# Graph attention with residual norm on eight cores: both groups' Gram products side by side, with doubled buffers

## The chip, the cores and the metric

The kernel runs on the 8 cores of one Trainium2 chip. Each core takes 16 of the 128 graphs and works alone; the weights are the same for all. The time is device time in microseconds of the slowest core, the median over several executions.

## The reference

x holds 128 graphs of 64 nodes with 512 features; adj is one 64 x 64 mask for all of them. With L, G, V and O the four 512 x 512 weights, for each graph:

```python
z_l, z_g, v = x @ L.T, x @ G.T, x @ V.T
zn  = z_l / max(norm(z_l), EPS)
A_l = max(zn @ zn.T, 0) * not_eye
d2  = max(sq + sq.T - 2 * z_g @ z_g.T, 0)      # sq = squared norms of the rows of z_g
A_g = exp(-d2 / (2 * sigma**2)) * not_eye
K   = w * rownorm(A_l * adj) + (1 - w) * rownorm(A_g * adj)   # w = sigmoid(gate_logit)
x   = layernorm(x + K @ v @ O.T)
```

## The kernel before

A core's 1024 rows are two groups (g = 0, 1) of 512, each of four tiles of 128 rows (two graphs). Wide products are made in split form: an operand is stored as a rounded part (hi) and a remainder (lo), and three products hi x hi, hi x lo, lo x hi are added in PSUM. ScalarE makes the hi parts and evicts PSUM, VectorE makes the lo parts.

Every engine's program is written out by hand, in order, with semaphores between them; nothing is scheduled automatically. TensorE's order (L554 to L580) is: a warm-up; the transposed projections z of group 0 on L and G (z_first, z_job), z(1, L, 0), the Gram block of group 0 (grams, L549: 128 products of 64 columns), the remaining seven z jobs of group 1 (84 products of 512 columns), c_job(0), the Gram block of group 1, c_job(1) to c_job(3), where c = V.T @ O.T is the product of two weights (12 products each); then the v jobs (x @ c, 12 products a tile), with the outputs K @ v between them: out_pair(0,0) and out_pair(0,2) behind v(1,0), out_pair(1,0) behind v(1,2), then v(1,3) in two halves among out(1,2) and out(1,3), and last_out_job with last_v. Four PSUM banks form a ring; a job that takes a bank waits until ScalarE (hi) and, for c, VectorE (lo) have read what lay there. v(0,0) reads c chunk by chunk and waits before each chunk for its lo part (L495).

A Gram block starts a chain that ends in kT_own, the transposed attention of a group. On VectorE: squared_norms (L812, L815), cosines (L804, L806); on GpSimd: norms (L319 to L332), with the inverse norms in cols; on SP: spread_cols (L256, L263), which stores cols to DRAM and reads it back broadcast over the partitions; on VectorE: distances (L821 to L828); on ScalarE: exps (L623); on VectorE: gravity and factors (L835 to L853); on SP: spread_factors (L270, L276), the same round trip for the row factors; on VectorE: direct_kT (L861, L865), which multiplies and adds. SP holds its queue for each store before it issues the loads (L257, L271). The chain's tiles (diag, lang0, dist, expd, att, att_T, cols, spread, factor and others) exist once, so group 1 waits in several places until group 0 has read them (L258, L272, L323, L619, L801, L849).

VectorE's order around it: squared_norms(0), cosines(0), distances(0), gravity(0), factors(0), c_part(0), direct_kT(0), squared_norms(1), cosines(1), c_part(1) to c_part(3), distances(1), gravity(1), factors(1), direct_kT(1), then for each tile of group 0 statistics (L879) and aggregate (L893), with last_kT_part (L872) behind tile 1; then v_part(1,2) (L776) and group 1's statistics. ScalarE's: z_parts, exps(0) ahead of the last four of them, c_part(0), seed_first_three (L637, which puts the residual rows into the banks of the first outputs), c_part(1) to c_part(3), exps(1), the v_parts (L596) with seeds among them, last_kT_part (L630), which waits for the kT of both groups, and behind it normalise(0,0) (L680), seed(1,2), v_part(1,1), normalise(0,1), seed(1,3,0), v_part(1,2), normalise(0,2), normalise(0,3), and so on to the end. GpSimd, behind norms(0) and norms(1): gather_last_kT (L340), which waits for the kT of both groups, then the variances and inverse roots of the normalisation (L349 to L362) in the order of the tiles.

Of the kernel before, what the change touches and what calls it, by code (L numbers as in the profile page):

```python
# [13 lines left out]
P = 128  # L14
# [4 lines left out]
def adj_resnorm(nc, x, xT, wT_lang, wT_grav, w_v, wT_o, adj, adj_T, gate_logit, log_sigma, out):  # L19
# [30 lines left out]
    with ExitStack() as ctx:  # L50
# [54 lines left out]
        diag = sb("diag", [P, TILES, 2, N])  # L105
        lang0 = sb("lang0", [P, TILES, N])
        dist = sb("dist", [P, TILES, N])
        expd = sb("expd", [P, TILES, N])
        att = sb("att", [P, TILES, 2, N])
        att_T = sb("att_T", [P, TILES, 2, N])  # L110
        norm2 = sb("norm2", [P, TILES, 2])
        cols = sb("cols", [P, TILES, 2])
        spread = sb("spread", [P, N, TILES, 2])
        clamped = sb("clamped", [P, TILES])
        exp_bias = sb("exp_bias", [P, TILES])
        rowsum = sb("rowsum", [P, TILES, 2])
        norm = sb("norm", [P, TILES])
        least_sum = sb("least_sum", [P, TILES, 2])
        deg = sb("deg", [P, TILES, 2])
        deg_r = sb("deg_r", [P, TILES, 2])  # L120
        factor = sb("factor", [P, TILES, 2])
        factor_spread = sb("factor_spread", [P, N, TILES, 2])
# [7 lines left out]
        spread_by_tile = spread[:, :, :, :].rearrange("p m t w -> p t w m")  # L130
# [47 lines left out]
        factor_loaded = sem("factor_loaded")  # L178
        lang_T_ready = sem("lang_T_ready")
# [43 lines left out]
        def _(sp):  # L223
# [29 lines left out]
            def spread_cols(g):  # L253

                sp.wait_ge(cols_ready, g * 3 + 3)
                sp.dma_start(cols_dram[g], cols[:, :, :].rearrange("p t w -> p (t w)")).then_inc(cols_stored, 16)  # L256
                sp.wait_ge(cols_stored, g * 16 + 16)  # L257
                if g > 0:  # L258
                    sp.wait_ge(dist_ready, g)
                    sp.wait_ge(lang_ready, g)  # L260
                for a in range(2):
                    rows_a = slice(a * N, (a + 1) * N)
                    sp.dma_start(spread[rows_a, :, :, :].rearrange("p m t w -> p (m t w)"),  # L263
                                 cols_dram[g, rows_a, :].rearrange("m c -> (m c)").partition_broadcast(N)
                                 ).then_inc(spread_loaded, 16)

            def spread_factors(g):

                sp.wait_ge(factor_ready, g * 2 + 2)
                sp.dma_start(factor_dram[g], factor[:, :, :].rearrange("p t w -> p (t w)")).then_inc(factor_stored, 16)  # L270
                sp.wait_ge(factor_stored, g * 16 + 16)  # L271
                if g > 0:  # L272
                    sp.wait_ge(scaled_T_ready, g)
                for a in range(2):
                    rows_a = slice(a * N, (a + 1) * N)
                    sp.dma_start(factor_spread[rows_a, :, :, :].rearrange("p n t w -> p (n t w)"),  # L276
# [3 lines left out]
            for g in range(GROUPS):  # L280
                spread_cols(g)
                spread_factors(g)
# [12 lines left out]
        def _(pool):  # L295
# [5 lines left out]
            pool.memset(least_sum[:, :, :], EPS_DEG).then_inc(consts, 1)  # L301
# [3 lines left out]
            pool.wait_ge(consts, 9)  # L305
# [4 lines left out]
            pool.wait_ge(consts, 11)  # L310
# [5 lines left out]
            def norms(g):  # L316

                pool.wait_ge(diag_ready, g * 2 + 2)
                pool.tensor_tensor(exp_bias[:, :], norm2[:, :, GRAV], exponent_scale[:, :],  # L319
                                   ALU.mult).then_inc(cols_ready, 1)  # L320
                pool.tensor_scalar(clamped[:, :], norm2[:, :, LANG], EPS_DEG * EPS_DEG, None,
                                   ALU.max).then_inc(clamp_ready, 1)
# [3 lines left out]
                pool.tensor_copy(cols[:, :, GRAV], norm2[:, :, GRAV]).then_inc(cols_ready, 1)  # L326
                pool.wait_ge(clamp_ready, g + 1)
                pool.tensor_tensor(cols[:, :, LANG], clamped[:, :], minus_half[:, :],
                                   ALU.pow).then_inc(cols_ready, 1)
                pool.tensor_tensor(norm[:, :], clamped[:, :], plus_half[:, :], ALU.pow).then_inc(norm_ready, 1)  # L330
                pool.wait_ge(norm_ready, g * 2 + 1)
                pool.tensor_tensor(least_sum[:, :, LANG], norm[:, :], least_sum[:, :, GRAV],  # L332
# [48 lines left out]
        def _(pe):  # L381
# [201 lines left out]
        def _(act):  # L583
# [32 lines left out]
            def exps(g):  # L616
                act.wait_ge(cols_ready, g * 3 + 3)
                act.wait_ge(dist_ready, g + 1)
                if g > 0:  # L619
                    act.wait_ge(grav_T_ready, g)  # L620
                    act.wait_ge(grav_ready, g)
                for t in range(TILES):
                    act.activation(expd[:, t, :], dist[:, t, :], ACT.Exp, bias=exp_bias[:, t:t + 1],  # L623
                                   scale=scal[:, 7:8]).then_inc(exp_ready, 1)
# [34 lines left out]
            def add_eps_to_last():  # L659

                i = GROUPS * TILES - 1
                act.wait_ge(consts, 10)
# [93 lines left out]
        def _(dve):  # L756
# [40 lines left out]
            def cosines(g):  # L797
# [6 lines left out]
                dve.scalar_tensor_tensor(out=lang0[:, :, :], in0=gram[g][:, :, LANG, :], scalar=0.0,  # L804
                                         in1=over_tiles(mask), op0=ALU.max, op1=ALU.mult).then_inc(lang0_ready, 1)
                dve.scalar_tensor_tensor(out=att_T[:, :, LANG, :], in0=gram[g][:, :, LANG, :], scalar=0.0,  # L806
                                         in1=over_tiles(mask_T), op0=ALU.max, op1=ALU.mult).then_inc(lang_T_ready, 1)

            def squared_norms(g):

                dve.wait_ge(gram_filled, g + 1)
                dve.tensor_tensor(flat(diag[:, :, :, :]), flat(gram[g][:, :, :, :]), ident_over_tiles(),  # L812
                                  ALU.mult).then_inc(diag_ready, 1)
                dve.wait_ge(diag_ready, g * 2 + 1)
                dve.tensor_reduce(norm2[:, :, :], diag[:, :, :, :], AX_X, ALU.add).then_inc(diag_ready, 1)  # L815

            def distances(g):
# [3 lines left out]
                dve.scalar_tensor_tensor(out=dist[:, :, :], in0=gram[g][:, :, GRAV, :], scalar=-2.0,  # L821
                                         in1=spread_by_tile[:, :, GRAV, :], op0=ALU.mult,
                                         op1=ALU.add).then_inc(dist_ready, 1)
                dve.wait_ge(lang0_ready, g + 1)
                dve.tensor_tensor(att[:, :, LANG, :], lang0[:, :, :], spread_by_tile[:, :, LANG, :],
                                  ALU.mult).then_inc(lang_ready, 1)
                dve.wait_ge(lang_T_ready, g * 2 + 1)
                dve.tensor_tensor(att_T[:, :, LANG, :], att_T[:, :, LANG, :],  # L828
                                  cols[:, :, LANG:LANG + 1].to_broadcast([P, TILES, N]),
                                  ALU.mult).then_inc(lang_T_ready, 1)  # L830

            def gravity(g):

                dve.wait_ge(exp_ready, g * TILES + TILES)
                dve.scalar_tensor_tensor(out=att[:, :, GRAV, :], in0=expd[:, :, :], scalar=1.0,  # L835
                                         in1=over_tiles(mask), op0=ALU.min, op1=ALU.mult).then_inc(grav_ready, 1)
                dve.scalar_tensor_tensor(out=att_T[:, :, GRAV, :], in0=expd[:, :, :], scalar=1.0,
                                         in1=over_tiles(mask_T), op0=ALU.min, op1=ALU.mult).then_inc(grav_T_ready, 1)

            def factors(g):  # L840
# [3 lines left out]
                dve.tensor_reduce(rowsum[:, :, :], att[:, :, :, :], AX_X, ALU.add).then_inc(sums_ready, 1)  # L844
                dve.wait_ge(norm_ready, g * 2 + 2)
                dve.wait_ge(sums_ready, g * 2 + 1)
                dve.tensor_tensor(deg[:, :, :], rowsum[:, :, :], least_sum[:, :, :], ALU.max).then_inc(sums_ready, 1)
# [3 lines left out]
                dve.reciprocal(deg_r[:, :, :], deg[:, :, :]).then_inc(factor_ready, 1)  # L851
                dve.wait_ge(factor_ready, g * 2 + 1)
                dve.tensor_tensor(factor[:, :, :], deg_r[:, :, :], w_pair[:, :, :],  # L853
# [174 lines left out]
```

## Time and profile before

| | us |
|---|---|
| median of 3 timed runs | 103.64 |
| lowest and highest of them | 102.63, 104.26 |
| profiled execution, its own time | 103.03 |
| its span, slowest core (core 5) | 101.3 |
| spans of the 8 cores | 100.2 to 101.3 |

The profile is of the slowest core of one execution; its times count from the start of the span. Matmuls overlap: a product's duration is longer than the distance from one start to the next, and the distance tells the rate.

### The profile page before, as it was taken

The numbers are of one execution on the slowest core, as the hardware profiler recorded it, in microseconds if no ns is written. First come the engines' busy times: TensorE is split into PE (matmuls) and PEld (weight loads), VectorE is DVE, ScalarE is ACT, GpSimd is POOL, SyncE is SP. The second block draws the span as 40 slices with busy tenths as digits, with TensorE's granted clock in tenths as the row PEclk, the third lists the DMA queues.
The fourth block names the chain that finished last, engine by engine and source line by source line (L and its number), as shares of the span: only waits on it lengthen the run. The fifth ranks groups of instructions, "written<-read, shape, count | busy, mean of one in ns | idle before, by whom it ended". The sixth has DMA issues, their size and how long they took to land.

```text
span 101.3 us, 2009 instructions; the slowest of 8 cores (100.2 to 101.3 us)
## 1 busy us (share of the span) xinstructions
PE 95.1 (94%) x660; PEld 78.2 (77%) x660; DVE 44.8 (44%) x100; ACT 43.5 (43%) x83; POOL 16.0 (16%) x54
## 2 busy tenths in 40 slices
PE   5999999999999999999999999999999999999900
PEld 5988888888888988888888898888888865858800
DVE  1072799045544880046100168223660067708860
ACT  2533244788766202245222430222742244777670
POOL 5000002000002028000000002800000013642830
PEclk9999999999999999999999999999999999999996
DMA  0898999999999000200030000020001200143164
GB/s 4 223 230 249 304 304 303 291 286 286 244 274 333 30 0 2 80 23 6 2 103 1 0 6 0 2 83 20 0 0 28 83 0 0 40 170 147 73 238 170
DMA packets 7930, 11.74 MB, mean 116 GB/s; under 512 B 1904, under 2 KB 2672, under 8 KB 7920
## 3 DMA queue, kind: packets, MB, share of 16 engines
q1 hardware_dynamic: 7488, 11.23, 37.2%
q10 hardware_dynamic: 432, 0.39, 1.3%
q8 instruction: 5, 0.08, 0.3%
q14 instruction: 5, 0.04, 0.1%
HBM read 9.50 MB, written 2.11 MB: 115 GB/s over the span
## 4 chain that ended last, share of the span: by engine, by line
PE 89%; DVE 2%; ACT 2%; issue 1%; POOL 1%; POOLq 1%; DVEq 0%; ACTq 0%
PE ring L415 22%; PE ring L497 19%; PE ring L398 11%; PE ring L434 9%; PE gram L549 8%; PE gram L415 5%; PE gram L409 4%; PE aux L415 3%; PE spare_bank L415 3%; PE ring L463 3%; PE gram L525 1%; PE gram L405 1%; PE aux L525 1%; ACT stage L680 1%; DVE stats L879 1%
## 5 line engine op out<-in xcount | busy, mean ns | idle before, releaser
L596 ACT ACTIVATE zT<-ring 128x512 f32<-128x512 f32 x12 | 7.2, 597 | 17.7 <-PE ring L415 16.0
L497 PE MATMUL ring<-w_hi,hT_hi 128*128 128x512 f32 (+1 forms) x36 | 13.4, 371 | 0.0
L497 PE MATMUL ring<-w_lo,hT_hi 128*128 128x512 f32 (+1 forms) x36 | 13.2, 365 | 0.0
L497 PE MATMUL ring<-w_hi,hT_lo 128*128 128x512 f32 (+1 forms) x36 | 13.1, 365 | 0.0
L780 DVE TENSOR_TENSOR w_lo<-stage,w_hi 128x512 fp32r<-128x512 f32 x16 | 10.5, 690 | 5.1 <-ACT w_hi L588 5.0
L415 PE MATMUL ring<-hT_hi,w_hi 128*128 128x512 f32 x32 | 12.6, 392 | 0.0
L415 PE MATMUL ring<-hT_hi,w_lo 128*128 128x512 f32 x32 | 12.5, 389 | 0.0
L415 PE MATMUL ring<-hT_lo,w_hi 128*128 128x512 f32 x32 | 12.5, 389 | 0.0
L776 DVE TENSOR_TENSOR w_lo<-ring,w_hi 128x512 fp32r<-128x512 f32 (+1 forms) x6 | 3.9, 648 | 17.4 <-ACT w_hi L596 17.4
L497 PEld LDWEIGHTS ring<-w_hi,hT_hi 128*128 128x128 f32 x36 | 6.8, 188 | 2.7 <-issue 1.6
L596 ACT ACTIVATE w_hi<-ring 128x512 fp32r<-128x512 f32 (+1 forms) x6 | 3.4, 563 | 12.1 <-PE ring L398 11.1
L588 ACT ACTIVATE w_hi<-stage 128x512 fp32r<-128x512 f32 x12 | 7.1, 625 | 3.2 <-DMA stage<-wT_grav 3.2
L549 PEld LDWEIGHTS gram<-zT 128*64 128x64 f32 x256 | 7.6, 138 | 0.7 <-issue 0.7
L549 PE MATMUL gram<-zT 128*64 128x64 f32 x256 | 7.9, 223 | 0.0
L497 PEld LDWEIGHTS ring<-w_hi,hT_lo 128*128 128x128 f32 x36 | 6.8, 188 | 1.1
L497 PEld LDWEIGHTS ring<-w_lo,hT_hi 128*128 128x128 f32 x36 | 6.8, 188 | 1.1
L787 DVE TENSOR_TENSOR hT_lo<-stage,hT_hi 128x512 fp32r<-128x512 f32 x8 | 5.3, 688 | 4.7 <-ACT hT_hi L592 4.7
L415 PEld LDWEIGHTS ring<-hT_hi,w_hi 128*128 128x128 f32 x32 | 6.0, 188 | 1.3
L415 PEld LDWEIGHTS ring<-hT_hi,w_lo 128*128 128x128 f32 x32 | 6.0, 188 | 1.3
L415 PEld LDWEIGHTS ring<-hT_lo,w_hi 128*128 128x128 f32 x32 | 6.0, 188 | 1.2
L596 ACT ACTIVATE stage<-ring 128x512 f32<-128x512 f32 x6 | 3.6, 592 | 6.5 <-PE ring L497 6.5
L398 PE MATMUL ring<-w_hi 128*128 128x512 f32 x16 | 6.3, 396 | 0.0
(151 smaller groups left out, 162.8 us busy)
## 6 DMA issues: line engine op xcount, KB each, us to landing
stage<-x SPq DMA_DIRECT2D x2, 1024.0 KB, 10.3
stage<-xT SPq DMA_DIRECT2D x7, 256.0 KB, 8.9
out<-stage SPq DMA_DIRECT2D x7, 256.0 KB, 2.0
stage<-wT_grav SPq DMA_DIRECT2D x4, 256.0 KB, 8.7
stage<-w_v SPq DMA_DIRECT2D x4, 256.0 KB, 5.7
stage<-wT_o SPq DMA_DIRECT2D x4, 256.0 KB, 8.0
stage<-wT_lang SPq DMA_DIRECT2D x3, 256.0 KB, 8.0
spread<-cols_dram SPq DMA_DIRECT2D x4, 128.0 KB, 2.8
```

The costliest lines, as they stand in the source:

```text
L398: last = pe.matmul(psum, a, b, start=(n == 1), stop=(n == 3 * len(pairs)))
L409: pe.matmul(gram_banks[0][:, 0:2 * P], rows_[:, 0:P], rows_, start=True, stop=True)
L415: last = pe.matmul(bank(("z", g, w, j)), a[w][:, c, j * P:(j + 1) * P], b[g][:, c, :], start=(c == 0 and n == 0), stop=(c == DC - 1 and n ...
L434: pe.matmul(bank(("z", g, w, j))[:, cols_], a[w][:, c, j * P:(j + 1) * P], b[g][:, c, cols_], start=start, stop=False, skip_group_check=j ...
L463: last = pe.matmul(bank(("z", g, w, j)), a[w][:, c, j * P:(j + 1) * P], b[g][:, c, :], start=False, stop=(n == 2), skip_group_check=j < DC ...
L497: last = pe.matmul(bank(name), a[g][:, c, tile], b[:, c, cols_], start=(c == 0 and n == 0), stop=(c == DC - 1 and n == 2))
L549: last = pe.matmul(gram[g][a * N:(a + 1) * N, t, w, :], zT[g][w][:, c, graph], zT[g][w][:, c, graph], start=(w == LANG and t == 0 and c == 0),
L588: act.activation(w_hi[w][:, c, :], stage[W_SLOT[w]][:, c, :], ACT.Copy).then_inc(w_hi_ready[w], 1)
L596: act.activation(dst, bank(name), ACT.Copy).then_inc(hi_written, 1)
L776: dve.tensor_tensor(dst, bank(name), hi_part.bitcast(F32), ALU.subtract).then_inc(lo_written, 1)
L780: dve.tensor_tensor(w_lo[w][:, c, :], stage[W_SLOT[w]][:, c, :], w_hi[w][:, c, :].bitcast(F32), ALU.subtract).then_inc(w_lo_ready[w], 1)
L787: dve.tensor_tensor(hT_lo[g][:, c, :], stage[XT_SLOT[g]][:, c, :], hT_hi[g][:, c, :].bitcast(F32), ALU.subtract).then_inc(h_lo_ready[g], 1)
```

## The change

Gram block 0 moves behind the z jobs of group 1, directly ahead of Gram block 1, and both stand ahead of c_job(0). All tiles of the chain from diag to factor_spread exist twice, one for each group (a second memset of least_sum raises the counts of consts by one), and the waits of group 1 on group 0's tiles go away. SP issues both groups' spread_cols ahead of both spread_factors. VectorE and ScalarE get new orders; the first write of att_T has a semaphore of its own (lang_T0_ready). The renamings (cols to cols[g] and the like) are left out below.

```diff
-        diag = sb("diag", [P, TILES, 2, N])
+        diag = [sb(f"diag{g}", [P, TILES, 2, N]) for g in range(GROUPS)]
...
             def spread_cols(g):
                 sp.wait_ge(cols_stored, g * 16 + 16)
-                if g > 0:
-                    sp.wait_ge(dist_ready, g)
-                    sp.wait_ge(lang_ready, g)
...
             def spread_factors(g):
                 sp.wait_ge(factor_stored, g * 16 + 16)
-                if g > 0:
-                    sp.wait_ge(scaled_T_ready, g)
...
             for g in range(GROUPS):
                 spread_cols(g)
+            for g in range(GROUPS):
                 spread_factors(g)
...
-            pool.memset(least_sum[:, :, :], EPS_DEG).then_inc(consts, 1)
+            for g in range(GROUPS):
+                pool.memset(least_sum[g][:, :, :], EPS_DEG).then_inc(consts, 1)
...
             def norms(g):
-                if g > 0:
-                    pool.wait_ge(cols_stored, g * 16)
-                    pool.wait_ge(lang_T_ready, g * 2)
...
                 z_job(0, GRAV, j)
-            z_job(1, LANG, 0)
+            for w in (LANG, GRAV):
+                for j in range(DC):
+                    z_job(1, w, j)
             grams(0)
-            for j in range(1, DC):
-                z_job(1, LANG, j)
-            for j in range(DC):
-                z_job(1, GRAV, j)
-            c_job(0)
             grams(1)
-            for i in range(1, DC):
+            for i in range(DC):
                 c_job(i)
...
             def exps(g):
-                if g > 0:
-                    act.wait_ge(grav_T_ready, g)
-                    act.wait_ge(grav_ready, g)
...
             z_part(1, LANG, 3)
-            exps(0)
             for j in range(DC):
                 z_part(1, GRAV, j)
             c_part(0)
+            c_part(1)
+            exps(0)
             seed_first_three()
-            c_part(1)
             c_part(2)
             c_part(3)
             exps(1)
...
             def cosines(g):
                 if g == 0:
                     dve.wait_ge(mask_ready, 2)
-                else:
-                    dve.wait_ge(lang_ready, g)
-                    dve.wait_ge(kT_ready, g)
...
             def factors(g):
-                if g > 0:
-                    dve.wait_ge(factor_stored, 16)
...
             squared_norms(0)
             cosines(0)
+            squared_norms(1)
+            cosines(1)
+            c_part(0)
             distances(0)
+            c_part(1)
             gravity(0)
             factors(0)
-            c_part(0)
-            direct_kT(0)
-            squared_norms(1)
-            cosines(1)
-            c_part(1)
+            distances(1)
             c_part(2)
             c_part(3)
-            distances(1)
             gravity(1)
             factors(1)
-            direct_kT(1)
+            direct_kT(0)
             for t in range(TILES):
+                if t == 1:
+                    direct_kT(1)
                 statistics(0, t)
                 aggregate(0, t)
                 if t == 1:
```

## Rows read from the trace of the kernel before

**Rows 1.** The page: busy time, share of the span and instructions of each engine
```profile
PE 95.1 (94%) x660; PEld 78.2 (77%) x660; DVE 44.8 (44%) x100; ACT 43.5 (43%) x83; POOL 16.0 (16%) x54
```

**Rows 2.** The chain that ended last, in order of time: start us, us, what
```profile
31.12 3.88 PE gram L549 x128
35.01 19.27 PE ring L415 x84
...
60.87 8.38 PE ring L398 x36
69.26 13.60 PE ring L497 x60
...
90.49 0.61 ACT w_hi L596
...
91.19 0.28 DVE w_lo L776
...
95.68 0.70 PE aux L537 x4
```

**Rows 3.** Timeline of VectorE: start us, us, engine, line, operation, out<-in [idle before]
```profile
35.62 0.69 DVE L812 TENSOR_TENSOR diag<-gram,ident_own 128x512 f32<-128x512 f32 x1
...
44.30 0.65 DVE L821 SCALAR_TENSOR_TENSOR dist<-gram,spread 128x256 f32<-128x256 f32 x1 [6.54 <-DMA spread<-cols_dram]
...
45.42 0.45 DVE L828 TENSOR_TENSOR att_T<-att_T,cols 128x256 f32<-128x256 f32 x1
...
70.06 0.69 DVE L776 TENSOR_TENSOR w_lo<-ring,w_hi 128x512 fp32r<-128x512 f32 x1 [2.03 <-ACT w_hi L596]
...
73.03 0.43 DVE L835 SCALAR_TENSOR_TENSOR att<-expd,mask 128x256 f32<-128x256 f32 x1 [0.84 <-ACT expd L623]
...
75.14 0.17 DVE L853 TENSOR_TENSOR factor<-deg_r,w_pair 128x8 f32<-128x8 f32 x1
81.13 1.16 DVE L861 TENSOR_TENSOR att_T<-att_T,factor_spread 128x512 f32<-128x512 f32 x1 [5.82 <-DMA factor_spread<-factor_dram]
82.40 0.43 DVE L865 TENSOR_TENSOR kT_own<-att_T 128x256 f32<-128x256 f32 x1
83.98 0.70 DVE L879 BATCH_NORM_STATS2 stats<-gram 128x6 f32<-128x512 f32 x1 [1.15 <-PE spare_bank L525]
...
84.88 0.70 DVE L879 BATCH_NORM_STATS2 stats<-spare_bank 128x6 f32<-128x512 f32 x1
```

**Rows 4.** Timeline of SP's queue, group 0's cols
```profile
39.10 0.33 SPq L256 DMA_DIRECT2D cols_dram<-cols  x1
40.59 1.08 SPq L263 DMA_DIRECT2D spread<-cols_dram  x2
```

**Rows 5.** Timeline of ScalarE
```profile
45.04 1.44 ACT L623 ACTIVATE expd<-dist,exp_bias,scal 128x64 f32<-128x64 f32 x4 [0.96 <-DVE dist L821]
...
86.65 0.78 ACT L680 ACTIVATE stage<-gram,shift,rstd 128x512 f32<-128x512 f32 x1 [1.79 <-POOL shift L362]
...
88.11 0.58 ACT L596 ACTIVATE stage<-ring 128x512 f32<-128x512 f32 x1
...
89.51 0.39 ACT L637 ACTIVATE spare_bank<-stage 128x256 f32<-128x256 f32 x1
```

**Rows 6.** Timeline of TensorE: products (PE) and weight loads (PEld)
```profile
70.45 0.39 PE L497 MATMUL ring<-w_hi,hT_hi 128*128 128x512 f32 x1
...
90.33 1.09 PE L525 MATMUL ring<-stage,kT_own 64*64 64x512 f32 x8
...
95.65 0.52 PEld L537 LDWEIGHTS aux<-last_v,last_kT 128*128 128x128 f32 x4 [0.34 <-issue]
```

**Rows 7.** Timeline of GpSimd
```profile
82.96 0.52 POOL L340 COPY last_kT<-kT_own 64x64 f32<-64x64 f32 x2 [17.26 <-DVE kT_own L865]
85.11 0.19 POOL L349 TENSOR_TENSOR var_eps<-moments,ln_eps 128x1 f32<-128x1 f32 x1 [1.63 <-DVE moments L893]
...
86.79 0.19 POOL L349 TENSOR_TENSOR var_eps<-moments,ln_eps 128x1 f32<-128x1 f32 x1 [0.23 <-issue]
```

More of the change, by code:

```diff
@@ L103, in adj_resnorm @@
         table_probe = sb("table_probe", [P, 1])
-        diag = sb("diag", [P, TILES, 2, N])
[L106 to L122, printed above, removed]
+        diag = [sb(f"diag{g}", [P, TILES, 2, N]) for g in range(GROUPS)]
+        lang0 = [sb(f"lang0{g}", [P, TILES, N]) for g in range(GROUPS)]
+        dist = [sb(f"dist{g}", [P, TILES, N]) for g in range(GROUPS)]
+        expd = [sb(f"expd{g}", [P, TILES, N]) for g in range(GROUPS)]
+        att = [sb(f"att{g}", [P, TILES, 2, N]) for g in range(GROUPS)]
+        att_T = [sb(f"att_T{g}", [P, TILES, 2, N]) for g in range(GROUPS)]
+        norm2 = [sb(f"norm2{g}", [P, TILES, 2]) for g in range(GROUPS)]
+        cols = [sb(f"cols{g}", [P, TILES, 2]) for g in range(GROUPS)]
+        spread = [sb(f"spread{g}", [P, N, TILES, 2]) for g in range(GROUPS)]
+        clamped = [sb(f"clamped{g}", [P, TILES]) for g in range(GROUPS)]
+        exp_bias = [sb(f"exp_bias{g}", [P, TILES]) for g in range(GROUPS)]
+        rowsum = [sb(f"rowsum{g}", [P, TILES, 2]) for g in range(GROUPS)]
+        norm = [sb(f"norm{g}", [P, TILES]) for g in range(GROUPS)]
+        least_sum = [sb(f"least_sum{g}", [P, TILES, 2]) for g in range(GROUPS)]
+        deg = [sb(f"deg{g}", [P, TILES, 2]) for g in range(GROUPS)]
+        deg_r = [sb(f"deg_r{g}", [P, TILES, 2]) for g in range(GROUPS)]
+        factor = [sb(f"factor{g}", [P, TILES, 2]) for g in range(GROUPS)]
+        factor_spread = [sb(f"factor_spread{g}", [P, N, TILES, 2]) for g in range(GROUPS)]
         kT_own = [sb(f"kT_own{g}", [P, TILES, N]) for g in range(GROUPS)]
@@ L128, in adj_resnorm @@
         last_v = sb("last_v", [P, D // 2])
-        spread_by_tile = spread[:, :, :, :].rearrange("p m t w -> p t w m")
+        spread_by_tile = [spread[g][:, :, :, :].rearrange("p m t w -> p t w m") for g in range(GROUPS)]
         stats = sb("stats", [P, GROUPS * TILES, 2, 6])
@@ L178, in adj_resnorm @@
         factor_loaded = sem("factor_loaded")
+        lang_T0_ready = sem("lang_T0_ready")
         lang_T_ready = sem("lang_T_ready")
@@ L661, in add_eps_to_last @@
                 i = GROUPS * TILES - 1
-                act.wait_ge(consts, 10)
+                act.wait_ge(consts, 11)
                 act.wait_ge(stats_ready, i + 1)
@@ L834, in gravity @@
                 dve.wait_ge(exp_ready, g * TILES + TILES)
-                dve.scalar_tensor_tensor(out=att[:, :, GRAV, :], in0=expd[:, :, :], scalar=1.0,
+                dve.scalar_tensor_tensor(out=att[g][:, :, GRAV, :], in0=expd[g][:, :, :], scalar=1.0,
                                          in1=over_tiles(mask), op0=ALU.min, op1=ALU.mult).then_inc(grav_ready, 1)
-                dve.scalar_tensor_tensor(out=att_T[:, :, GRAV, :], in0=expd[:, :, :], scalar=1.0,
+                dve.scalar_tensor_tensor(out=att_T[g][:, :, GRAV, :], in0=expd[g][:, :, :], scalar=1.0,
                                          in1=over_tiles(mask_T), op0=ALU.min, op1=ALU.mult).then_inc(grav_T_ready, 1)
@@ L936, in _ @@
                     w_part(GRAV, 0)
-            dve.wait_ge(consts, 10)
+            dve.wait_ge(consts, 11)
             for a in range(2):
```

64 lines of the change are left out of this document (32 added, 32 removed).

## Prediction

> **What bounds the kernel now.** I read the busy shares first: TensorE is busy 95.1 of 101.3 us, the two next engines under half of it [rows 1]. Then the chain of waits in order of time, because a share doesn't say whether the gaps of the others matter. It stays on TensorE without a break up to 90.4 us, and the reader should see that products follow each other at one spacing: 60 in 13.60 us is 0.2267 us each, and 84 in 19.27 us is 0.23 us more than 84 x 0.2267 = 19.04 [rows 2]. That excess stands only where a Gram block ends and 512-column products resume; 36 products after the second block take 8.38 instead of 8.16, again 0.22 more. A Gram block itself takes 3.88 us. From 90.4 us the chain leaves TensorE: ScalarE evicts v(1,2) at 90.49, VectorE makes its low part at 91.19, and by way of normalise(1,0) on ScalarE the last product starts at 95.68 [rows 2]. So there are two regimes: up to 90.4 us only TensorE's stalls count, behind it the order of ScalarE's queue counts.
>
> **What the change takes away.** (a) Both Gram blocks now stand together, so the return to wide products is paid once: 0.22 to 0.23 us less. In numbers: 84 products from 31.12 end at 50.16, the blocks end at 54.04 and 57.92, and c_job's 48 products end at 57.92 + 0.23 + 10.88 = 69.03, where they ended at 69.26 [rows 2]. (b) The doubled buffers remove the waits of group 1 on group 0 in SP, GpSimd, ScalarE and VectorE. They were worth nothing: group 1's chain could start only after its Gram block at 60.87 [rows 2], when group 0's distances (44.30 [rows 3]) were long read, and on VectorE group 0's last use stood earlier in the same queue. The Trainium skill's "Trainium Kernel Development and Optimization" (section Best Practices) names double-buffering as a way to overlap transfers with compute; by that the 5.82 us that VectorE sat idle for factor_spread [rows 3] should turn into time won. The trace has TensorE busy through all of that idle time, so the sum here takes nothing. One more small memset on GpSimd and the doubled tiles' space are off every path.
>
> **What the change adds in the c stage.** Group 0's chain starts 19 us later and its VectorE work now lies between the c_parts. Diagonal to distances took 35.62 to 44.30, 8.68 us, GpSimd and both transfers included [rows 3]. One handover between engines is about 0.1 us (90.49 + 0.61 to 91.19 [rows 2]). Then:
> - distances(0) can run at 54.04 + 0.1 + 8.68 = 62.8, the inputs of distances(1) are there at 66.7. SP holds its queue from 39.10 to 41.67, 2.57 us, for one group's steps [rows 4], less than the 3.88 between the groups, so it doesn't hold up the second; spread_factors(0), now queued behind spread_cols(1), has its factors only at 68.
> - distances(0) frees VectorE after 1.5 us (44.30 to the end of the third at 45.87, the next starts a tenth before [rows 3]), at 64.3. c(1) ends at 57.92 + 0.23 + 24 x 0.2267 = 63.6, its eviction (0.58 [rows 5]) at 64.3, and exps(0), which now waits behind it on ScalarE, takes 1.44 [rows 5]: 64.2 to 65.7.
> - gravity(0) and factors(0): 73.03 to 75.31, 2.28 us [rows 3], so 65.8 to 68.0. distances(1), inputs there since 66.7, 68.0 to 69.4. c_part(2) 69.4 to 70.1, c_part(3), 0.6 behind it, 70.0 to 70.7 (0.69 each [rows 3]). ScalarE's share is earlier: three seeds of at most 0.6 from 65.6 put the eviction of c(2) at about 67.3, where it ended at 66.3 on TensorE; c(3) is evicted by 69.7.
> - v(0,0) needs these parts chunk by chunk. Its chunk 2 began at 70.45 [rows 6], would now begin at 70.22, and chunk 3 three products later at 70.90.
>
> So c_part(2) is there about 0.1 us before its product, or 0.1 us after its weight load, which goes one product (0.23) ahead, at 69.99. The trace shows one load behind a wait: that of last_kT, which doesn't depend on last_v, began at 95.65, 0.03 ahead of its product at 95.68, not earlier [rows 2, 6]. So a wait holds the load too, and I take a stall of 0.1 us, with bounds of 0 and 0.5: nothing in the rows makes it negative, and half a microsecond is what three steps late by some 0.2 us would make. In the Trainium skill's "TensorE: Matmul & The Clock Gate" (section Architectural detail: the array is 16× 32×32, not 1× 128×128) TensorE may pull a weight load ahead of products in flight; if it did so across a wait the deadline would be 70.22 and the stall nothing. The trace disagrees for the one place that shows it.
>
> The rest of both chains lies beside v products: exps(1) 69.7 to 71.1, gravity(1) and factors(1) to 73.5, direct_kT(0) to about 75.3 (1.70 [rows 3]), factor_spread of group 1 by 73.5 + 5.8 = 79.3. All of it is due at out_pair(0,0), about 82.7: hidden.
>
> **What the change adds in the tail.** direct_kT(1) had ended at 82.83, in VectorE's idle time [rows 3]. It now stands behind statistics(0,0) and aggregate(0,0), which wait for the first output, and so begins where statistics(0,1) began, at 84.88 (its inputs there for 5 us), and ends 1.70 later at 86.58. Behind the same wait, on GpSimd, stands gather_last_kT, and behind that all the variances; on ScalarE last_kT_part, and behind it every normalise. In the clock of TensorE's old schedule:
> - GpSimd's gather: 86.71 to 87.23 (0.13 behind kT, 0.52 [rows 7]); the first variance began at 85.11 and, with the 0.24 that GpSimd takes between batches (that batch was done by 86.55, a handover ahead of normalise(0,0) at 86.65 [rows 5], the next began at 86.79 [rows 7]), now at 87.47.
> - normalise(0,0) came 1.54 after that variance (85.11 to 86.65 [rows 5, 7]): 89.01, 2.36 later than before.
> - ScalarE runs on in order: v(1,1) is evicted 1.46 later, 90.47 to 91.05 (88.11 before), and the seed of (1,3,0) ends 3.25 later (86.65 to 89.90 [rows 5]), at 92.26, so the eviction of v(1,2), 90.49 before, starts at 92.2: **1.7 us later**. The 0.6 us that ScalarE had been idle before it are used up in that.
> - out_pair(1,0), at 90.33 before [rows 6], waits for v(1,1): 91.15. TensorE is 0.8 late then, and has caught nothing up when it waits for last_v, but that is less than the 1.7, so it adds nothing.
> - From the eviction of v(1,2) the chain is the old one (low part, statistics(1,0), GpSimd, normalise(1,0), last_v, last product, two statistics, store) with the same neighbours, so the end moves by 1.7.
>
> Bounds of this term: 0.8 from below, if only the stall of out_pair(1,0) counts; 2.4 from above, if all of the 2.36 of normalise(0,0) arrives at the end. I take 1.7, as ScalarE's rows add up to it.
>
> **The sum.** -0.23 + 0.1 + 1.7 = +1.6 us. The profiled execution took 103.03 us (span 101.3, 1.7 around it): 104.6, span 102.9. The three timed runs have a median of 103.64 and lie between 102.63 and 104.26; with the profiled one their mean is 103.39, 0.36 above the profiled. I add the change to that: 105.0 us, 1.5%.
>
> **The rivals.**
> *Tail absorbed (not slower).* In place of ScalarE's queue the idle time in it decides: it was idle 1.79 us before normalise(0,0) [rows 5] and 0.6 before v(1,2). If kT(1) comes no more than 0.6 us too late for normalise(0,0), so by 84.8, v(1,2) is evicted on time, and only -0.23 + 0.1 are left: 103.3 us. For it: 3.75 us of delay shrink to 2.36 already on GpSimd. Against it: this would need another 1.76 us out of a queue whose durations are all measured. 0.09.
> *The c stage stalls (slower).* distances(1) now stands ahead of c_part(2) and c_part(3) on VectorE, so whatever holds it holds v(0,0), where TensorE has no other work. It decides from 68.0 on, 1.3 us after the inputs are due; beyond that each microsecond is one of the end, and the tail's 1.7 still come on top. A round trip that is late by 2.3 us would cost 1.0: 106.0 us. For it: the parts have some 0.1 us to spare, where they had 0.4 before (c_part(3) ended at 70.75 [rows 3], its product began three products after 70.45 [rows 6], at 71.13). Against it: 1.3 us of slack on the transfers. 0.19.
> *Double-buffering pays (faster by over 2%).* The removed waits were on the path after all: up to the 5.82 us of VectorE's idle [rows 3], say half, 100.5 us. Against it: TensorE has no idle time in which a gain could lie. 0.02.
>
> **How the numbers follow.** The likeliest case, 1.6 us later, has 0.70: 105.0, on its own 104.2 to 105.8 (the runs of one kernel differ by 1.6 us from end to end, a median of three by less, and the terms' bounds add half a microsecond). The range of 103.6 to 106.4 leaves out about a tenth at each end: most of the absorbed case below, the far part of the stalled case above. This kernel's measurement can tell about 2%, 2.07 us, from no change. The likeliest case crosses that with about 0.12, the c stage's with 0.16: slower 0.28, faster 0.02, within 2% 0.70.
>
> **What would show it.** Right if: 48 c products start right behind two Gram blocks with one excess of 0.23; v(0,0)'s chunks 2 and 3 show gaps of 0 to 0.3; direct_kT(1) follows the first aggregate; the gap before v(1,2)'s eviction on ScalarE is gone and out_pair(1,0) starts 0.7 to 0.9 late; the last product 1.5 to 1.7 later. Wrong if kT(1) is late and the last product isn't (then ScalarE's queue was no path), if the time is lost ahead of 82 us (then the c stage is the cause), or if the wide products' spacing behind the double Gram block isn't 0.2267.

## The result, and the profile after

The kernel after the change takes 106.46 us (median of 6 runs) where the kernel before takes 103.17 (6 runs beside them): a ratio of 1.0311, with a 95% interval of 1.0280 to 1.0343. It is slower by 3.2 us. One of the six runs of after took 117.64 us, with a granted clock of 0.82 to 0.91 on cores 4 to 7, and is left out of the ratio. The forecast was 1.6 us slower and so within 2%; what was measured is twice that and beyond 2%, and the median lies 0.06 us above the upper end of the range given.

The profiled execution of after took 106.54 us, its span is 105.0. Read first the page's busy shares and the chain's shares by engine, for the slowest core (core 6):

```profile
PE 94.4 (90%) x660; PEld 77.4 (74%) x660; DVE 44.7 (43%) x100; ACT 43.2 (41%) x83; POOL 16.1 (15%) x55
...
PE 63%; DVE 8%; POOL 7%; DMA 6%; issue 6%; ACT 4%; POOLq 1%; SPq 0%; DVEq 0%; ACTq 0%
```

The work is the same as in [rows 1]; TensorE is even busy 0.7 us less. What is new is in the chain: it was TensorE for 89% and is now for 63%, with DMA, VectorE, GpSimd and ScalarE in it. Then the cores of after, each with its span and mean granted TensorE clock:

```profile
core 1: 104.5 us, clock 0.977
core 2: 102.2 us, clock 0.992
...
core 5: 102.0 us, clock 0.990
core 6: 105.0 us, clock 0.979
```

The eight spans of before lay within 1.1 us; these lie within 3.0. So the loss isn't the same on every core, and it has to be counted core by core. The clock isn't what tells them apart: the stretch from z0 to v(0,0) in the table below is equally long on all. The chain of core 6 in order of time (start us, us, what) shows where it leaves TensorE, which in [rows 2] it did at 90.4 us for the first time:

```profile
49.39 3.91 PE gram L544 x128
53.39 0.70 DVE diag L798
...
56.88 2.11 DMA cols_dram<-cols
...
59.55 4.64 DMA spread<-cols_dram
...
64.36 0.64 DVE dist L807
...
70.34 0.61 DVE w_lo L765
...
71.08 12.51 PE ring L492 x54
...
85.75 1.22 DVE att_T L845
87.06 0.44 DVE kT_own L849
...
93.16 0.59 ACT w_hi L588
...
98.18 0.70 PE aux L532 x4
```

From the end of the first Gram block the chain is group 0's softmax chain: transfers, distances(0), and so on to c_part(2); from the first output on it is direct_kT(1) (L845, L849). To count, I took four marks from each core's timelines: the start of the first product of z_job(0, GRAV, 0), into bank aux (z0), of v(0,0), of out_pair(0,0) and of the last product job; then SP's last store, which follows the last product by 3.02 us on all cores of both kernels. What v(0,0) loses is what its products take beyond the even spacing of 0.2267 us; where chunk 2 waits, that wait stands in brackets.

| | z0 | v(0,0) from z0 | lost in v(0,0) | out_pair(0,0) from z0 | last product from out_pair(0,0) | last store to end | span |
|---|---|---|---|---|---|---|---|
| before, all 8 | 19.1 to 20.1 | 49.01 | none | 62.70 | 12.89 | 2.52 to 2.74 | 100.2 to 101.3 |
| after, core 0 | 19.41 | 48.64 | 0.28 (0.15) | 62.61 | 14.66 | 3.27 | 103.0 |
| core 1 | 19.59 | 48.65 | 0.54 (0.44) | 62.88 | 14.67 | 4.34 | 104.5 |
| cores 2 to 5 | 18.8 to 19.9 | 48.64 | 0.08 to 0.12 | 62.41 to 62.45 | 14.66 to 14.68 | 3.13 to 3.56 | 102.0 to 103.4 |
| core 6 | 19.30 | 48.65 | 1.87 (1.77) | 64.22 | 14.66 | 3.81 | 105.0 |
| core 7 | 19.73 | 48.64 | 0.78 (0.69) | 63.11 | 14.69 | 3.19 | 103.7 |

The slowest core of after against that of before (core 5): z0 comes 0.78 earlier (19.30 for 20.08), TensorE saves 0.37, v(0,0) to out_pair(0,0) takes 1.88 longer, the tail costs 1.77, the last store 1.25 (3.81 for 2.56): 3.75 us, and the spans differ by 3.7. Three costs, then, and a small gain. The rows behind each follow.

**TensorE.** Timeline of TensorE, core 6 (start us, us, engine, line, operation, [idle before]):

```profile
49.32 7.69 PE L544 MATMUL gram<-zT 128*64 128x64 f32 x256
56.93 0.50 PE L393 MATMUL ring<-w_hi 128*128 128x512 f32 x1
57.27 0.39 PE L393 MATMUL ring<-w_lo,w_hi 128*128 128x512 f32 x1
...
69.08 0.39 PE L492 MATMUL ring<-w_hi,hT_lo 128*128 128x512 f32 x1
71.08 0.47 PE L492 MATMUL ring<-w_hi,hT_hi 128*128 128x512 f32 x1 [1.61 <-DVE w_lo L765]
...
92.17 1.09 PE L520 MATMUL ring<-stage,kT_own 64*64 64x512 f32 x8 [1.04 <-ACT stage L588]
...
98.18 0.68 PE L532 MATMUL aux<-last_v,last_kT 128*128 128x128 f32 x4 [0.63 <-ACT last_v L606]
```

The two Gram blocks run as one and the c products follow with one excess, as forecast. At 71.08, chunk 2 of v(0,0) waits for c_part(2): it starts 2.00 us behind the product before it, 1.77 more than the spacing. At 92.17 out_pair(1,0) waits 1.04 us for ScalarE (forecast 0.8). The weight loads of the same stretch:

```profile
71.05 0.19 PEld L492 LDWEIGHTS ring<-w_hi,hT_hi 128*128 128x128 f32 x1 [2.00 <-issue]
...
98.15 0.52 PEld L532 LDWEIGHTS aux<-last_v,last_kT 128*128 128x128 f32 x4 [0.80 <-issue]
```

Behind a wait, the load starts 0.03 us ahead of its product, twice, as in [rows 6]: the wait holds the load too. Of the Trainium skill's "TensorE: Matmul & The Clock Gate" (section Architectural detail: the array is 16× 32×32, not 1× 128×128) I had said that a load pulled ahead across a wait would spare the stall; these rows show none pulled ahead there.

**The c stage.** Timeline of SP's queue in after, core 6:

```profile
56.88 0.33 SPq L257 DMA_DIRECT2D cols_dram<-cols  x1
59.05 1.10 SPq L261 DMA_DIRECT2D spread<-cols_dram  x2
60.58 0.33 SPq L257 DMA_DIRECT2D cols_dram<-cols  x1
64.42 1.08 SPq L261 DMA_DIRECT2D spread<-cols_dram  x2
```

Timeline of VectorE in after, core 6:

```profile
53.39 0.69 DVE L798 TENSOR_TENSOR diag<-gram,ident_own 128x512 f32<-128x512 f32 x1 [18.48 <-PE gram L544]
...
64.36 0.63 DVE L807 SCALAR_TENSOR_TENSOR dist<-gram,spread 128x256 f32<-128x256 f32 x1 [2.92 <-DMA spread<-cols_dram]
...
68.84 0.64 DVE L807 SCALAR_TENSOR_TENSOR dist<-gram,spread 128x256 f32<-128x256 f32 x1
...
70.25 1.28 DVE L765 TENSOR_TENSOR w_lo<-ring,w_hi 128x512 fp32r<-128x512 f32 x2
...
84.71 0.70 DVE L863 BATCH_NORM_STATS2 stats<-gram 128x6 f32<-128x512 f32 x1 [8.95 <-PE spare_bank L520]
...
85.75 1.21 DVE L845 TENSOR_TENSOR att_T<-att_T,factor_spread 128x512 f32<-128x512 f32 x1
87.06 0.43 DVE L849 TENSOR_TENSOR kT_own<-att_T 128x256 f32<-128x256 f32 x1
```

Diagonal to distances takes 53.39 to 64.36, 10.97 us, where 8.68 was counted [rows 3]. The whole delay of 2.3 us passes on to c_part(2), since VectorE is busy from 64.36 on with steps in a fixed order. SP waits 2.17 us for the small store (1.49 in [rows 4]), 0.7 of the delay, and distances(0) starts 5.31 us behind the issue of the loads (3.71 there), the other 1.6. On core 5 the same view has distances(0) at:

```profile
61.59 0.63 DVE L807 SCALAR_TENSOR_TENSOR dist<-gram,spread 128x256 f32<-128x256 f32 x1 [0.70 <-DMA spread<-cols_dram]
```

The forecast in that core's clock is the same to 0.1 us: its first block ends 34.04 behind z0, as on core 6 (53.34 - 19.30), so at 52.79, and 0.1 + 8.68 on top are 61.57. There chunk 2 doesn't wait, and v(0,0) loses 0.09 us. The forecast was right for the core whose rows it used, in this execution. In the kernel before, VectorE's timeline on core 6 had the slower trip already, hidden by TensorE's z products:

```profile
35.01 0.69 DVE L812 TENSOR_TENSOR diag<-gram,ident_own 128x512 f32<-128x512 f32 x1
...
45.37 0.64 DVE L821 SCALAR_TENSOR_TENSOR dist<-gram,spread 128x256 f32<-128x256 f32 x1 [8.21 <-DMA spread<-cols_dram]
```

That is 10.36 us, and 10.24 on core 7; the other six cores took 8.60 to 8.84. So two cores of before already showed 1.6 to 1.7 of the 2.3 us. It isn't a property of these cores: in e5 below, which has the order of before up to here, it is cores 1, 4 and 5 that take 10.14 to 10.28, and core 6 takes 9.29. In the packet records of the loads on core 6 of after, five packets of 2 KB that begin at 62.09 to 62.14 take 1.31 to 1.45 us each; on core 5 none takes over 0.15. What held them isn't shown.

**The tail.** Timeline of ScalarE in after, core 6:

```profile
89.98 0.78 ACT L669 ACTIVATE stage<-gram,shift,rstd 128x512 f32<-128x512 f32 x1 [1.76 <-POOL shift L357]
...
91.44 0.58 ACT L588 ACTIVATE stage<-ring 128x512 f32<-128x512 f32 x1
...
93.16 0.58 ACT L588 ACTIVATE w_hi<-ring 128x512 fp32r<-128x512 f32 x1
```

And of GpSimd:

```profile
87.62 0.52 POOL L335 COPY last_kT<-kT_own 64x64 f32<-64x64 f32 x2 [25.80 <-DVE kT_own L849]
```

From out_pair(0,0) (83.52) to normalise(0,0) it is 6.46 us, against 3.86 before [rows 5]: 2.60 later, 2.36 was forecast. The eviction of v(1,2) at 93.16 has no idle time ahead of it any more.

**The last store.** The view of the DMA engines, core 6 of after, from 101.0 us: what they moved in 40 slices of 0.1 us, a queue (packets, MB, share), and the last store (KB, us to landing):

```profile
GB/s 0 0 0 0 82 184 369 389 287 348 348 369 308 297 317 358 297 338 328 328 133 41 20 20 21 10 10 31 20 20 31 21 0 0 0 0 0 0 0 0
...
q14 instruction: 1, 0.01, 2.2%
...
out<-stage SPq DMA_DIRECT2D x1, 128.0 KB, 3.5
```

The same view of core 6 of before, from 97.9 us:

```profile
GB/s 328 369 389 430 369 369 226 41 0 0 133 348 338 358 369 328 358 277 113 0 0 0 0 0 0 0 0 0 0 0 0 0 0 0 0 0 0 0 0 0
...
out<-stage SPq DMA_DIRECT2D x1, 128.0 KB, 2.3
```

In before, all engines end together. In after, the rate falls from about 330 to 20 GB/s and stays there for a microsecond: a sixteenth, so one of the 16 DMA engines still works when the others are done. In the same stretch of after lies a packet of queue 14, an instruction fetch of 8 KB, and before there is none there. In the trace's packet records the fetch took 1.38 us from 101.42 on core 6 and 1.57 from 100.77 on core 1, 3.2 and 3.6 us behind the last product; in before on core 5 it came 1.35 behind it and took 0.31. It is so on all eight cores: 3.2 to 3.6 us behind the last product in after, 1.2 to 1.6 in before, where the last store isn't yet issued.

### The profile page after: what moved, and what is told of

It reads as the page before. It is cut to its first block, busy times and chain, and to the rows that moved or that the text cites. A ratio compares the mean times of both kernels' runs of the same rounds, so it can differ in the third digit from the quotient of the medians.

```text
span 105.0 us, 2000 instructions; the slowest of 8 cores (102.0 to 105.0 us)
## 1 busy us (share of the span) xinstructions
PE 94.4 (90%) x660; PEld 77.4 (74%) x660; DVE 44.7 (43%) x100; ACT 43.2 (41%) x83; POOL 16.1 (15%) x55
## 4 chain that ended last, share of the span: by engine, by line
PE 63%; DVE 8%; POOL 7%; DMA 6%; issue 6%; ACT 4%; POOLq 1%; SPq 0%; DVEq 0%; ACTq 0%
PE ring L410 21%; PE ring L492 12%; PE ring L429 8%; PE gram L410 5%; DMA spread<-cols_dram 4%; PE gram L544 4%; PE gram L404 3%; PE aux L410 3%; PE spare_bank L410 3%; PE ring L458 3%; POOL rstd L348 2%; DMA cols_dram<-cols 2%; DVE stats L863 1%; ACT w_hi L588 1%; DVE att_T L845 1%
## 5 line engine op out<-in xcount | busy, mean ns | idle before, releaser
L798 DVE TENSOR_TENSOR diag<-gram,ident_own 128x512 f32<-128x512 f32 x2 | 1.4, 692 | 20.1 <-PE gram L544 20.1
```

## The experiments

Theory: the loss has three parts, (1) direct_kT(1) behind the first output, 1.8 us on every core; (2) group 0's trip ahead of c_part(2) in VectorE's order, 0.1 to 1.9 us by core; (3) SP's fetch, moved into the last store because SP's program lost its three waits for g > 0, 0.6 to 1.8 us by core. Rivals: one of them alone, or the doubled buffers themselves. Ratios are against before, run beside each.

**One part undone at a time.** e1_kt_early puts direct_kT(1) back ahead of the statistics:

```diff
             direct_kT(0)
+            direct_kT(1)
             for t in range(TILES):
-                if t == 1:
-                    direct_kT(1)
```

> The changed kernel with direct_kT(1) put back ahead of statistics(0,0). In the changed kernel's trace the last product starts 14.67 us behind out_pair(0,0) on every core, 12.90 before: 1.77 us of the 3.2 us that the change costs. Theory (GpSimd's and ScalarE's queues behind the late kT of group 1 set that distance): it goes back to 12.9 on all cores, ScalarE is idle again ahead of the eviction of v(1,2), out_pair(1,0) no longer waits 1.04 us, and the time falls by about 1.8 us, to a ratio of 1.012 to 1.016 against the kernel before. Rival (the end is set by the stores, which come late for another reason): the distance falls, but the time by less than 0.7 us, ratio over 1.024.

Measured: 1.0115 (1.0029 to 1.0201), 104.77 us. The last product comes 12.89 us behind out_pair(0,0) on all cores, as before the change, and out_pair(1,0) waits for nothing; waits of up to 0.76 us in v(0,0) and the long last stores (3.04 to 4.32 us) stay. Some 2 of the 3.1 per cent are the tail.

e2_c_first moves c_part(2) and c_part(3) ahead of distances(1), gravity(0) and factors(0), and on ScalarE ahead of exps(0) and the seeds:

```diff
             distances(0)
             c_part(1)
-            gravity(0)
-            factors(0)
-            distances(1)
             c_part(2)
             c_part(3)
+            distances(1)
+            gravity(0)
+            factors(0)
```

> The changed kernel with c_part(2) and c_part(3) ahead of distances(1), gravity(0) and factors(0) on VectorE and ahead of exps(0) and the seeds on ScalarE. In the changed kernel's trace v(0,0) stands still ahead of its chunk 2 for 1.77 us on core 6, 0.69 on core 7, 0.43 on core 1, 0.15 on core 0 and not at all on the others, and the time is that of the slowest core. Theory (the round trip of spread in group 0, which differs from core to core, reaches c_part(2) through VectorE's order): v(0,0) has no gap over 0.1 us on any core, spans differ by about 1 us less between cores, time 0.8 to 1.5 us less, ratio 1.016 to 1.024. Rival (the gap comes from evictions or from v(0,0)'s own operands): gaps of 0.4 us and more stay on some core and the ratio stays over 1.026.

Measured: 1.0305 (1.0277 to 1.0334), 106.38 us. The mechanism held: no core has a gap in v(0,0), and the last product is 77.0 us behind z0 on all eight, though distances(0) on core 2 came 11.40 us behind its diagonal, later than on core 6 of after. The price missed: no time was won, and the intervals of the two kernels leave room for some 0.4%. The slowest core is now core 2, whose last store takes 4.73 us. SP's waits on that core (engine, line, waited for: us in total, times, longest):

```profile
SPq L289 <- DMA out<-stage: 4.1, 1, 4.1
```

The time is the maximum over eight cores, and parts (2) and (3) differ from core to core. In the table of after, core 6 without its 1.87 us would end at 103.1, and core 1, which has the longest store, without its 0.54 at 104.0: of 1.87 us only 1.0 would be won there, as an estimate. Both parts also change from one execution to the next: in e2 three cores have stores of 4.31 to 4.73 us. That this hid all of the 1.0 is argued and not shown.

e3_sp_pad gives SP three waits on a semaphore that is long satisfied, so that its program is as long as it was:

```diff
             for g in range(GROUPS):
                 spread_cols(g)
+            for _ in range(3):
+                sp.wait_ge(cols_stored, 16)
```

> The changed kernel with three more waits on SP, all of them long satisfied, so that SP has as many instructions ahead of its last stores as in the kernel before. In the changed kernel the last store ends 3.1 to 4.3 us behind its issue, 2.5 to 2.8 before, and a fetch of 8 KB of instructions, at 1.2 us behind the last product before, falls 3.2 to 3.6 us behind it, within the last store (its issue is at 3.02). Theory (SP's own instruction fetch moved when three of its waits went, and holds up one of the 16 DMA engines of the last store): the fetch goes back to about 1.2 us, the store ends 2.5 to 2.8 us behind its issue on all cores, time 0.6 to 1.2 us less, ratio 1.020 to 1.025. Rival (the stores are slow because they crowd together in the later tail): the last store still takes over 3.1 us, ratio 1.028 to 1.034.

Measured: 1.0221 (1.0125 to 1.0317), 105.84 us. The last store takes 2.45 to 2.56 us on all cores; the fetch is back at 1.4 to 1.7 us behind the last product on all eight. The interval reaches up to the ratio of after, so the time by itself doesn't settle it; the eight last stores do. Losses in v(0,0) of up to 0.78 us (0.67 of it chunk 2's wait) and the tail of 14.67 remain.

**All parts undone**, by the three edits together:

> All three edits together: direct_kT(1) ahead of statistics(0,0), the c parts first, three more satisfied waits on SP. Theory (these three are the whole cost, and the two Gram blocks side by side save 0.37 us on TensorE): last product 75.2 us behind the first aux product of z(0) on every core, 75.6 before, 77.1 to 78.9 in the changed kernel; ratio 0.994 to 0.999. Rival (something else in the change costs too, such as contention or a later factor round trip that makes kT of group 1 late again): ratio 1.004 or more, and a distance over 75.6.

Measured: 1.0032 (0.9993 to 1.0071), 103.48 us. Gaps and long stores are gone, but the tail is 13.27 to 14.46, not 12.89: a new wait. Moving group 0's factors behind distances(1) sets both groups' factor stores close together. Timeline of SP's queue in e4, core 7:

```profile
73.63 0.33 SPq L268 DMA_DIRECT2D factor_dram<-factor  x1
75.12 1.07 SPq L272 DMA_DIRECT2D factor_spread<-factor_dram  x2
76.29 1.23 SPq L268 DMA_DIRECT2D factor_dram<-factor  x1
79.52 1.07 SPq L272 DMA_DIRECT2D factor_spread<-factor_dram  x2
```

Group 1's store, issued while group 0's loads are in flight, is followed 3.2 us later (2.8 to 3.2 on the eight cores), group 0's 1.5. kT_own(1) is ready at 85.7, and the statistics of group 0's outputs, behind it on VectorE, have to wait again.

**The same parts alone, on the kernel before.** e5_before_kt_late delays direct_kT(1) as the change does; e6_before_sp_short takes out SP's waits; e7_buffers_only doubles the buffers and pads SP, with every order as before.

```diff
# e5_before_kt_late
-            direct_kT(1)
             for t in range(TILES):
+                if t == 1:
+                    direct_kT(1)
# e6_before_sp_short
-                if g > 0:
-                    sp.wait_ge(dist_ready, g)
-                    sp.wait_ge(lang_ready, g)
...
-                if g > 0:
-                    sp.wait_ge(scaled_T_ready, g)
# e7_buffers_only
-        diag = sb("diag", [P, TILES, 2, N])
+        diag = [sb(f"diag{g}", [P, TILES, 2, N]) for g in range(GROUPS)]
...
+            for _ in range(3):
+                sp.wait_ge(cols_stored, 16)
```

> The kernel before with one thing of the change: direct_kT(1) between aggregate(0,0) and statistics(0,1). Nothing else moves, SP keeps its waits. Theory (the late kT alone makes the longer tail): last product 14.6 to 14.7 us behind out_pair(0,0) on all cores, out_pair(1,0) waits about 1.0 us for the eviction of v(1,1), last store still 2.5 to 2.8 us behind its issue, time 1.77 us more, ratio 1.015 to 1.019. Rival (the tail's length in the changed kernel needs the other changes too): distance under 14, ratio under 1.010.

Measured: 1.0187 (1.0169 to 1.0206). The last product is 14.67 us behind out_pair(0,0) on every core, out_pair(1,0) waits 1.04, the last stores stay short (2.48 to 2.81) but for one of 3.25, on core 1, where the fetch began late, 1.96 us behind the last product, and ran for 1.42, into the store. The tail is shown from both sides: it costs 1.77 us whoever makes it.

> The kernel before without the three waits that the change takes from SP (two in spread_cols, one in spread_factors; they are covered by the order of VectorE's work, so nothing else moves). Theory (SP's fetch of 8 KB of instructions then falls into the last store): the fetch comes 3 to 3.7 us behind the last product instead of 1.2, the last store ends 3.1 to 4.5 us behind its issue instead of 2.5 to 2.8, time 0.6 to 1.6 us more, ratio 1.006 to 1.016. Rival (the fetch is late in the changed kernel because its tail is longer): store under 2.9 us, ratio 0.998 to 1.002.

Measured: 1.0176 (1.0152 to 1.0200), 104.93 us. The last product is where it was, 75.6 us behind z0 on all cores; only the last store is longer, 3.14 to 4.46 us, and the fetch comes 3.0 to 3.5 us behind the last product on all eight. Three waits fewer, and nothing else, cost 1.8 us. The view of the DMA engines on core 6 of e6, from 98.5 us:

```profile
GB/s 82 0 123 287 369 328 389 287 389 307 287 338 348 317 297 328 307 195 21 0 0 0 0 20 41 20 20 20 20 31 20 10 20 20 31 20 21 10 0 0
...
q14 instruction: 1, 0.01, 3.5%
```

> The doubled buffers of the changed kernel with every engine in the order of the kernel before, and three long satisfied waits on SP in place of the three that went. Theory (the waits that the buffers remove cost nothing): last product 75.6 us behind the first aux product of z(0), as before, ratio 0.998 to 1.002. Rival (they were on the path): 75.0 us or less, ratio under 0.995.

Measured: 0.9993 (0.9974 to 1.0012). The doubled buffers neither cost nor give anything when SP's program keeps its length.

**What the c stage is worth by itself.** e3_sp_pad again and, beside it on the same chip, the same with the c parts first (the edits of e2 and e3), so that the fetch doesn't mask them:

> The kernel of the first run with three padding waits on SP once more, for a narrower interval beside the next one. Theory: ratio 1.018 to 1.026 (Gram blocks together -0.4%, late kT +1.8%, c stage on the slowest core +0.5 to +1.0%).

> Padding waits on SP and the c parts ahead of distances(1); kT of group 1 stays late. The c parts first alone took every gap out of v(0,0) and left the time where it was (1.0305), which the theory puts down to the last store: with the instruction fetch in it, its length differs from core to core by more than the gaps of v(0,0), so that the slowest core is set there. Theory: without that fetch the c stage shows in the time, ratio 1.012 to 1.016, 0.5 to 1.0% under the run beside it. Rival (the c stage costs nothing that reaches the end, on any core that counts): both runs within 0.3% of each other.

Measured: 1.0183 (1.0129 to 1.0237) and 1.0093 (1.0061 to 1.0124). The difference is 0.9%, by the two intervals 0.3 to 1.5%. e11 has no gap in v(0,0) on any core, a tail of 14.67 and last stores of 2.52 to 2.69 us. The profiled execution of e10 took 244.78 us, so its own gaps aren't known; in e3, the same kernel, v(0,0) lost up to 0.78 us, and 0.9% agrees with that. The same edit that bought nothing that shows in e2 buys 0.9% once the fetch is out of the store.

**Why group 0's small store is slow.** In after, an instruction fetch of 16 KB on queue 8 falls beside it (at 56.52 for 1.38 us on core 6). Theory: the fetch delays the store; rival: the core does. e12_fetch_earlier is e3 with the warm-up as 80 products of 64 columns in place of 20 of 256, so that TensorE's fetches fall elsewhere:

```diff
-                for _ in range(rippled):
-                    pe.matmul(gram_banks[0][:, 0:2 * P], rows_[:, 0:P], rows_, start=True, stop=True)
+                for _ in range(4 * rippled):
+                    pe.matmul(gram_banks[0][:, 0:N], rows_[:, 0:P], rows_[:, 0:N], start=True, stop=True)
```

> Padding waits on SP, and TensorE's warm-up in 80 products of 64 columns instead of 20 of 256, so that TensorE fetches its next 16 KB of instructions some 120 instructions earlier. In the changed kernel this fetch (0.9 to 1.4 us on one DMA engine) began at 56.5 to 57.1 us, when SP stores group 0's cols (issue at 56.3 to 57.5), and the store took 1.7 to 2.2 us from issue to the next step of SP, 1.49 in the kernel before, where no fetch lies beside it. Theory (the store waits behind the fetch on their common DMA engine): the fetch falls some 1.8 us earlier, the store takes 1.5 to 1.6 us on every core, and v(0,0)'s gaps shrink by about 0.5 us; ratio 1.014 to 1.022. Rival (the store is slower for another reason): it stays at 1.7 us and over.

Measured: 1.1382 (1.1341 to 1.1423), far outside what was expected: the warm-up became four times as long. Timeline of TensorE in e12, core 0:

```profile
3.66 14.69 PE L406 MATMUL gram<-ripple 128*128 128x64 f32 x68
```

The disputed wait can still be read: with the fetch over before it, SP waits 1.48 to 1.50 us for group 0's store on all 8 cores, for 1.70 to 2.17 in after; in before, with no fetch beside it, it is 1.48 to 1.49 on all 8. The theory holds for the store. distances(0) still starts 3.6 to 5.4 us behind the issue of the loads, by core, as in after (3.5 to 5.3); why isn't settled. So of the 2.3 us on core 6 the fetch explains 0.7.

**The version that beats both.** e9_best_order keeps the Gram blocks side by side, pads SP, has direct_kT(1) early, and orders VectorE so that c parts and both factor stores each have room (ScalarE's seeds go behind exps(1)):

```diff
             distances(0)
             c_part(1)
+            c_part(2)
             gravity(0)
             factors(0)
-            distances(1)
-            c_part(2)
             c_part(3)
+            distances(1)
             gravity(1)
             factors(1)
             direct_kT(0)
+            direct_kT(1)
             for t in range(TILES):
-                if t == 1:
-                    direct_kT(1)
```

> Both Gram blocks side by side, direct_kT(1) ahead of statistics(0,0), three satisfied waits on SP, and an order in which c_part(2) and then gravity(0) and factors(0), and c_part(3), stand ahead of distances(1), so that group 0's factors leave about 4 us earlier than with all three edits of the last set, whose kT of group 1 came late by 0.4 to 1.5 us because its factor store waited behind group 0's factor loads. Theory: no gap over 0.1 us in v(0,0), kT of group 1 done by out_pair(0,0), last product 75.2 us behind the first aux product of z(0) on every core (75.6 before), ratio 0.994 to 0.999. Rival (round trips of the two groups are too close together for any order): distance over 75.6 on some core, ratio 1.000 or more.

Measured: 0.9966 (0.9942 to 0.9989), 102.87 us against 103.27. The last product is 75.22 us behind z0 on all cores, 0.38 earlier than before: with every new cost taken away, the gain on TensorE is what remains.

## Why the prediction was half right

- *TensorE, -0.23.* Right in kind, a little small: -0.37 on all cores. The sum counted the return to wide products alone. The two blocks together also take less than two of them: 7.61 us from the first Gram product to the next wide one (49.32 to 56.93), against 2 x 3.88.
- *The doubled buffers remove waits that "were worth nothing".* Right for what they guarded: e7 shows 0.9993. The Trainium skill's "Trainium Kernel Development and Optimization" (section Best Practices) counts on overlap from double-buffering; here there was no time on TensorE for it to fill, as the sum had it. **Wrong for the waits as instructions**: this is a term that the sum lacks. SP's program became shorter by three, and its fetch moved into the last store: 0.6 to 1.8 us by core (e3 and e6, from both sides). That the fetch is SP's own follows from these two runs, in which nothing but SP's program differs; how the length sets its moment wasn't tried.
- *The c stage, 0.1 with bounds of 0 and 0.5.* **This step failed**, on the cores that count: 1.87 us on core 6, 0.78 on core 7 and 0.54 on core 1; 0.28 on core 0 is within the bounds, and cores 2 to 5 lose 0.08 to 0.12, the 0.1 of the sum. The rows were those of one core in one execution, and the bounds came from the same core. The rival *the c stage stalls* named the place and the sign, but put the slack of 1.3 us in front of distances(1). What came late was group 0's trip, which had no such slack: late by 2.3 us it cost 1.87, not 1.0. Alone it is worth 0.9% (e11 against e10). The step that SP's queue doesn't hold up group 1 missed as well, without a cost: group 1's cols store took 3.84 us on core 6, and VectorE still had no idle time ahead of distances(1).
- *The tail, 1.7.* Right in every link that the rows show: direct_kT(1) behind the first aggregate, the gather, normalise(0,0) 2.6 later, no idle time ahead of v(1,2); 1.77 on all cores. e1 and e5 show it from both sides. The rival *tail absorbed* fell.
- *The sum.* On cores 2 to 5 the last product comes 77.09 to 77.12 us behind z0, 1.5 more than before, against 1.6 forecast: -0.37, 0.1 and 1.77. What doubled it is what differs between cores, and the time is that of the slowest.

## What to carry to other kernels

Before a cost is hidden "by 0.1 us", read the wait in question on every core: the slowest decides, and a trip that one core makes in 8.7 us another makes in 10.4, and not the same core each time. Costs that differ from core to core add only in part, so undoing one of them may show nothing (e2) though it is worth 0.9% when the other is gone (e11). Waits that are always satisfied are still instructions: look where the queues of kind "instruction" lie, above all near the last store.

## What the runs showed of the hardware

- An instruction fetch uses the DMA engines that move data. On core 2 of e2 the packet records have one of 8 KB at 102.34 to 102.65, and the last packets of the store, 2 KB and less, one after another behind it up to 104.1. One of 8 KB beside the last 128 KB store left a single engine's share, 20 of some 330 GB/s, to finish a microsecond late, about two in e6. The Trainium skill's "DMA: Bandwidth & Descriptors" (section Queues, rings and completion order) has a transfer's semaphore land behind all earlier writes of that DMA engine, across its queues; a store that is done only when its slowest engine is agrees with the 3.5 us against 2.3.
- A small store issued while loads of the same queue are in flight is done about when they are: 60.58 to 64.42, 3.84 us on core 6 of after, and 3.2 in e4, against 1.5 alone. On all eight cores of after, SP goes on behind it 0.06 to 0.11 us after distances(0), which waits for those loads, has started. By the section of the Trainium skill just named this would be expected, and the trace agrees.
- The warm-up's products took 0.216 us each with 64 columns (68 in 14.69 us), as long as those with 256 in before (17 in 3.63 us of its chain, 0.214 each). No run here shows why.
